# First norm's weight and offset as two more columns of the tokens' transfer, the column table moved to SyncE's queue

### What does this kernel compute?

```python
def _layernorm(x, g, b, eps=1e-05):
    mu = jnp.mean(x, axis=-1, keepdims=True)
    var = jnp.var(x, axis=-1, keepdims=True)
    return (x - mu) * jax.lax.rsqrt(var + eps) * g + b
...
h = _layernorm(x, ln1_g, ln1_b)
x = _attention(h, h, sa_wq, sa_wk, sa_wv, sa_wo, sa_bo) + x      # 16 heads of 64
h = _layernorm(x, ln2_g, ln2_b)
x = _attention(h, cond_emb, ca_wq, ca_wk, ca_wv, ca_wo, ca_bo) + x
h = _layernorm(x, ln3_g, ln3_b)
p = h @ ff_w1 + ff_b1
a, gate = (p[..., :D_FF], p[..., D_FF:])
x = a * gelu(gate) @ ff_w2 + ff_b2 + x
```

### What does the change do?

The array of tokens that the kernel reads gets two more columns, the weight and the offset of the first norm, row by row (row p holds the numbers of feature p). They land in one tile of 130 columns, of which `x` is the first 128. The first norm takes its two scalars from there. The table `cols` is two columns narrower, is loaded on SyncE's queue behind the key mask, and VectorE waits for it ahead of the second norm's `hT`.

```diff
-COLS = [("L0_xattn_ln1_g", 1), ("L0_xattn_ln1_b", 1), ("L0_xattn_ln2_g", 1), ("L0_xattn_ln2_b", 1),
+COLS = [("L0_xattn_ln2_g", 1), ("L0_xattn_ln2_b", 1),
...
-        x, xb = sb("x", [128, D]), sb("xb", [128, D])
+        x_in, xb = sb("x_in", [128, D + 2]), sb("xb", [128, D])
+        x = x_in[:, 0:D]
...
         def load(sp):
-            sp.dma_start(x[:, :], a["x"]).then_inc(sem("x_in"), 16)
+            sp.dma_start(x_in[:, :], a["x"]).then_inc(sem("x_in"), 16)
             sp.dma_start(sa_wq[:, :], a["sa_wq"]).then_inc(sem("sa_wq_in"), 16)
             sp.dma_start(sa_wk[:, :], a["sa_wk"]).then_inc(sem("sa_wk_in"), 16)
             sp.dma_start(sa_wv[:, :], a["sa_wv"]).then_inc(sem("sa_wv_in"), 16)
             sp.dma_start(mask_k[:, :, :], a["mask_k"]).then_inc(sem("mask_k_in"), 16)
+            sp.dma_start(cols[:, :], a["cols"]).then_inc(sem("cols_in"), 16)
             sp.dma_start(ctxa[0][:, :, :], a["ctx"][0]).then_inc(sem("ctx0_in"), 16)
...
         def load_small(act):
             act.dma_start(ident[:, :], a["ident"]).then_inc(sem("ident_in"), 16)
-            act.dma_start(cols[:, :], a["cols"]).then_inc(sem("cols_in"), 16)
...
-            if n == "ln0":
+            if n == "ln1":
                 dve.wait_ge(*upto("cols_in", 16))
...
             dve.wait_ge(*upto("x_in", 16))
-            ln_dve(dve, "ln0", v(0, "ln1_g"), v(0, "ln1_b"))
+            ln_dve(dve, "ln0", x_in[:, D:D + 1], x_in[:, D + 1:D + 2])
```

More of the change, by code:

```diff
@@ L1750, in laid_out @@
         own = {
-            "x": np.concatenate([w("x")[mine], w("x")[mine, 2 * S - SLOT:S]], axis=1).reshape(B * SLOT, D),
+            "x": np.concatenate([np.concatenate([w("x")[mine], w("x")[mine, 2 * S - SLOT:S]], axis=1).reshape(B * SLOT, D),
+                                 w("L0_xattn_ln1_g")[:, None], w("L0_xattn_ln1_b")[:, None]], axis=1),
             "ctx": np.pad(np.concatenate([w("ctx_768")[mine], extra], axis=2).reshape(B, KP, NC, CA),
```

### What does the profiler show before the change?

The page is one execution under the profiler, slowest core; times in us unless marked ns, Lnnn a source line. Parts: engine busy times, 40 slices in busy tenths (PEclk is TensorE's granted clock), DMA queues, the critical chain, the costliest instruction groups (busy, mean ns, idle before and its releaser), DMA issues.

```text
span 206.1 us, 4080 instructions; the slowest of 8 cores (203.8 to 206.1 us)
## 1 busy us (share of the span) xinstructions
PE 187.3 (91%) x1682; PEld 150.9 (73%) x1682; DVE 115.1 (56%) x218; ACT 113.7 (55%) x190; POOL 59.8 (29%) x77
## 2 busy tenths in 40 slices
PE   0298979989999999999999999999998899998894
PEld 0295968768888878888887798488666566776794
DVE  4028865977866747564123244844898794750031
ACT  2025655668778778577896566252312546455532
POOL 7701037895314422422355054121400000000010
PEclk9999999999999999999999999999999999999999
DMA  5999992000000000000000000000000000000000
GB/s 62 300 317 318 186 265 94 2 5 0 2 0 3 0 0 0 3 0 0 0 0 5 0 0 0 3 0 0 5 0 0 3 0 3 3 3 3 3 0 13
DMA packets 3458, 8.25 MB, mean 40 GB/s; under 512 B 784, under 2 KB 1296, under 8 KB 3440
## 3 DMA queue, kind: packets, MB, share of 16 engines
q1 hardware_dynamic: 3152, 7.92, 13.9%
q10 hardware_dynamic: 288, 0.08, 0.2%
HBM read 7.93 MB, written 0.07 MB: 39 GB/s over the span
## 4 chain that ended last, share of the span: by engine, by line
PE 78%; DVE 11%; ACT 4%; DMA 4%; issue 2%; POOL 1%; ACTq 0%; DVEq 0%; POOLq 0%
PE ps L1166 5%; PE ps L1037 5%; PE ps L599 5%; PE ps L606 5%; PE ps L653 5%; PE ps L655 4%; PE ps L600 4%; PE ps L654 4%; PE ps L660 4%; DMA cols<-in_cols 4%; PE ps L518 3%; PE ps L1237 3%; DVE pmax L538 3%; PE ps L348 3%; ACT pT L623 3%; DVE pmax L1071 2%
## 5 line engine op out<-in xcount | busy, mean ns | idle before, releaser
L633 POOL TENSOR_TENSOR p_lo<-pT,p_hi 125x448 fp32r<-125x448 f32 x20 | 23.8, 1191 | 40.9 <-ACT p_hi L629 40.9
L614 ACT ACTIVATE pT<-ps 125x448 f32<-125x448 f32 x48 | 26.2, 545 | 13.6 <-PE ps L606 12.6
L623 ACT ACTIVATE pT<-ps 125x2016 f32<-125x2016 f32 (+1 forms) x12 | 20.0, 1665 | 19.2 <-PE ps L1166 19.2
L629 ACT CAST p_hi<-pT 125x448 fp32r<-125x448 f32 x48 | 27.3, 568 | 1.4
L545 DVE TENSOR_REDUCE pmax<-ps 128x1 f32<-128x500 f32 x30 | 19.9, 675 | 11.7 <-PE ps L518 11.6
L633 DVE TENSOR_TENSOR p_lo<-pT,p_hi 125x448 fp32r<-125x448 f32 x28 | 18.4, 659 | 12.3 <-ACT p_hi L629 11.9
L319 POOL TENSOR_TENSOR rstd<-var,neg_half 128x1 f32<-128x1 f32 x6 | 3.3, 556 | 74.2 <-DVE var L301 74.2
L1071 DVE TENSOR_REDUCE pmax<-ps 112x1 f32<-112x500 f32 x30 | 18.5, 671 | 5.2 <-PE ps L1037 5.1
L599 PE MATMUL ps<-q_lo,c_hi 96*125 96x448 f32 x48 | 18.2, 380 | 0.0
L653 PE MATMUL ps<-p_hi,cv_hi 125*97 125x448 f32 x48 | 17.7, 370 | 0.1
L606 PE MATMUL ps<-q_hi,c_hi 97*125 97x448 f32 x48 | 17.7, 369 | 0.0
(11 more groups left out here) (186 smaller groups left out, 364.5 us busy)
## 6 DMA issues: line engine op xcount, KB each, us to landing
ctxa<-in_ctx SPq DMA_DIRECT2D x2, 594.0 KB, 10.4
full<-in_full SPq DMA_DIRECT2D x1, 541.0 KB, 12.2
sa_wq<-in_sa_wq SPq DMA_DIRECT2D x1, 512.0 KB, 7.5
sa_wk<-in_sa_wk SPq DMA_DIRECT2D x1, 512.0 KB, 8.4
sa_wv<-in_sa_wv SPq DMA_DIRECT2D x1, 512.0 KB, 10.1
sa_wo<-in_sa_wo SPq DMA_DIRECT2D x1, 512.0 KB, 9.8
ca_wq<-in_ca_wq SPq DMA_DIRECT2D x1, 512.0 KB, 13.6
ca_wo<-in_ca_wo SPq DMA_DIRECT2D x1, 512.0 KB, 18.1
```

What stands on the lines that cost most here:

```text
L614: act.activation(pT[g % DEPTH], ps[0:KP, 2 + g % 3, 0:HS], ACT.Exp, scale=scale).then_inc(sem(n + ".p"), 1)
L623: act.activation(pT_step[p % 2][:, 0:ROW_TILES * cols_].rearrange("p (k r x) -> p r k x", k=STEP_CHUNKS, r=ROW_TILES), ps[0:KP, SCORE_BANK ...
L629: act.copy(p_hi[g % DEPTH][:, :], pT[g % DEPTH][:, :]).then_inc(sem("ca0.ph"), 1)
L633: eng.tensor_tensor(p_lo[g % DEPTH][:, :], pT[g % DEPTH][:, :], p_hi[g % DEPTH][:, :].bitcast(F32), ALU.subtract).then_inc(sem("ca0" + sig ...
```

### How fast was the old version?

| | |
|---|---|
| time, median of 3 runs | 208.26 us (208.09 to 209.24) |
| the profiled execution's own time | 207.91 us |
| its span, slowest core (all: 203.8 to 206.1) | 206.1 us |
| TensorE matmul busy | 187.3 us, 91% |
| VectorE busy | 115.1 us, 56% |
| ScalarE busy | 113.7 us, 55% |
| GpSimd busy | 59.8 us, 29% |
| share of the chain that ended last: TensorE, VectorE, transfers | 78%, 11%, 4% |
| moved by DMA | 8.25 MB |
| matmul busy from 0 to 9 us, and from 9 to 13 us | 0.45 us, 3.73 us |

### What happened to the run time?

Faster: a run takes 1.0% less time than it did.

The changed kernel took 206.54 us (median of 4 runs, 206.41 to 206.79) against 208.75 us for the kernel before in the same comparison (4 runs, 208.09 to 209.99): ratio 0.990, 95% interval 0.9863 to 0.9936.

The account below looks back on a forecast made before the run. The first projection was held by the table and sa_wq, the kernel afterwards bound by TensorE and VectorE. From 208.26 us, 0.6 for the wait and 0.1 for earlier sa_wq gave 207.6 us, range 206.9 to 208.4.

Parts of the forecast that it names:

- The wait for the table turns into a wait for sa_wq, and about 0.6 us come off: Kernel start: first projection, no longer held by the table, waits for sa_wq and starts near 8.7 us instead of 9.27.
- The table's rows away from sa_wq bring it in 0.1 us earlier: Kernel start: without the table's small rows beside it, sa_wq may land slightly earlier, estimated at 0.1 us.
- One more issue on SyncE is harmless, and the rest runs shifted: SyncE's queue: context lands near 15.6 us, needed at 20.79, so one or two microseconds' delay has room; later work simply shifts.
- its way to a slower kernel: SyncE's queue: table's 128 small rows delay context and weights, about 209.4 us; chance of over 0.5% slower 0.08.
- 208.26 minus the gain of one core gives the time: Whole kernel: 208.26 us less 0.6 for the wait and 0.1 for sa_wq, about 207.6 us.

### Why was the prediction right in its mechanism and wrong in its time?

**The main cause.** The kernel became faster because its first projection starts earlier on every core, for two reasons. VectorE no longer waits for the table of column vectors: with this alone (the columns travel with the tokens, the table stays where it was) the mean core was 0.57 ± 0.10 us shorter, and the kernel took 207.73 us against 208.22 (12 and 35 runs). And the table's 128 small rows no longer pass beside sa_wq, the weights that are waited for next: putting the same rows back as a transfer that nothing reads made the mean core of the changed kernel 0.31 ± 0.11 us longer, 207.32 us against 206.89; issuing the table only after sa_wq had landed, and not beside it, made the mean core 0.33 ± 0.13 us shorter. Together this is 0.9 us, and the changed kernel's mean core was 0.79 ± 0.11 us shorter than before, in 12 and 22 runs. A rival is that falls of TensorE's clock, which came more often before the change, make up the difference. They make up a small part: without the cores that had one, the whole is 0.68 ± 0.09 us, the removed wait alone 0.44 ± 0.09, and the table's rows 0.33 ± 0.10 and 0.31 ± 0.12.

**The wait for the table turns into a wait for sa_wq, and about 0.6 us come off: right.** The forecast was that without the wait for the table the first projection would wait for sa_wq instead, as the table landed at 8.78 us and sa_wq at 8.65 on the slowest core. After, the scaled tokens were ready at 6.46 us on the slowest core and TensorE began at 7.37, released by sa_wq. From the landing of sa_wq to the projection it took 0.76 us before and 0.13 after, in the mean of the cores. The price held too: 0.57 ± 0.10 us.

**The table's rows away from sa_wq bring it in 0.1 us earlier: this term was mis-sized.** It measured 0.3 us. The forecast named the effect, but its 0.1 us had no duration from a row behind it. That an added, unread transfer of the same 13.5 KB costs this is shown; whether by its 128 rows or by its bytes is not, as 16 rows of the same bytes came out in between. An estimate from the changed kernel's profile: SyncE's queue moved 0.92 MB in 4 us, and at that rate 13.5 KB take 0.06 us, so bytes alone would be a small part of 0.3. Moving the table ahead of sa_wq in the same queue, where it landed by 3.95 us, brought the mean core only 0.43 ± 0.10 us: sa_wq then took 5.70 us to land, no more than with nothing beside it, but was issued 0.47 us later.

**One more issue on SyncE is harmless, and the rest runs shifted: right, but for 0.07 us told next.** The forecast gave the context room for a delay, and as its way to a slower kernel it named a context and weights that come too late, at about 209.4 us. In the mean of the cores the context was issued at 3.49 us before and at 3.88 after, landed at 13.03 and 13.26, and was needed at 19.53 and 18.39; on no core was the room under 4.1 us. (The forecast reckoned 10.4 us to landing, the median of both halves of the context; the first half took 8.7 on that core.) From the second norm's scaled tokens to the end the mean core took 176.39 us before and 176.38 after.

**A small cost that the forecast had at nothing.** It lies between the first scores and the second norm. VectorE began to write the second `hT` 13.77 us behind the first scores in the two kernels that wait for the table ahead of the first `hT`, and 13.82 or 13.83 in the six profiles with the wait ahead of the second, to within 0.01 us on every core, and TensorE's next projection followed 0.07 us later than before. The table had landed long before, at 10.79 us in the mean of the changed kernel and by 14.7 in all six, so this is no wait for the transfer. The wait instruction itself is the likely cause, but the six also share the wider tile of tokens, and no run parts the two.

**208.26 minus the gain of one core gives the time: this step failed too.** The sum moved one core's path and took the rest as fixed. The time is that of the last of eight cores, and which core is last is a draw: the range of sa_wq's landing within one execution is 2 us. In the first comparison, of four runs a side, the median fell by 2.2 us to 206.54, where the mean core was 1.1 us shorter in the two profiles; four runs on either side were too few for a difference of half a per cent. With 12 and 23 runs the median fell by 1.2 us, to 206.89, just under the range. A second draw is TensorE's clock, which can fall late in the kernel: in 24 of 55 runs of the kernel before one or more cores had a mean granted clock of 0.992, in the changed kernel in 2 of 16. Without these runs the medians of the larger comparison are 207.65 and 206.77 us, 0.9 apart, where they were 208.09 and 206.89 with them. So of the 1.2 us about 0.3 belong to the clock. The falls were rarer in every kernel with the columns in the tokens' tile and the wait moved (9 of 60 runs, wherever the table was), and not in the one that only moved the table ahead of sa_wq (5 of 10 runs), although its mean core was 0.43 us shorter too. So they go with something that those kernels share, and not with the place of the table's rows; what it is was not tried and stays open.

**A part was given back in the first profile.** The stretch from the first projection to the first scores was 0.29 us longer after (6.91 against 6.62 us). TensorE's matmuls there begin at one every 0.22 us and go on at one every 0.12, and the moment of that step lay 4.14 us behind the start of the projection before and 4.79 after, in the mean of the cores. In the second profile of the changed kernel it was 4.29 us and the stretch 6.67, so this is scatter and no cost of the change.

### What carries over to other kernels?

A wait that ends 0.13 us after another one is worth that difference and the work between it and the next step (here 0.49 us), and no more, until one asks what the removed transfer did to the other: see what stands in the queues beside the transfer that will be waited for next, and move out of its way what is needed only later. Small vectors that are needed first can ride as extra columns of a tile that must come anyway. And where the time is that of the last of several cores, a forecast should start from the mean of the cores and how they scatter, not from the core that happened to be last in the profile, and a change of half a per cent needs a dozen runs a side.

### What did the runs show of the hardware?

TensorE's clock rose at a different moment on each core of one execution: of the 32 matmuls of the first two projections, 13 to 24 ran at the lower level (421 ns each by the records, against 275) in the kernel before and 15 to 28 in the changed one. We read this as the step from 1.2 to 2.4 GHz; TensorE had done only one transpose before the first projection. The windows over these first microseconds show a granted clock of 1.00 all the same: the clock records of a core begin with the rise (at 12.32 us on core 0 of the kernel before, within 0.1 us of the step in the matmuls), and some cores have none. Here the matmuls' own durations are the row to read. The page "TensorE: Matmul & The Clock Gate" of the Trainium skill, section "What's actually happening", calls the number of slow matmuls run-variable, and the trace agrees, with this spread.

The clock can also fall late in the kernel. It did on one core of the kernel before with its table loaded ahead of sa_wq on SyncE's queue; TensorE's windows on that core (columns: stretch, length, PE busy and matmuls, granted clock, DMA share, GB/s), and then a neighbour's:

```profile
158.00:160.00 2.00, 1.66 (x5) 1.00 0.00 0
160.00:161.00 1.00, 0.89 (x6) 0.73 0.00 0
161.00:162.00 1.00, 1.00 (x16) 0.50 0.06 16
162.00:163.00 1.00, 1.00 (x20) 0.50 0.00 0
163.00:164.00 1.00, 1.00 (x32) 0.57 0.00 0
164.00:166.00 2.00, 2.00 (x43) 1.00 0.00 0
```

```profile
158.00:160.00 2.00, 1.66 (x4) 1.00 0.00 0
160.00:161.00 1.00, 1.00 (x25) 1.00 0.00 0
161.00:162.00 1.00, 1.00 (x41) 1.00 0.08 16
```

At 0.50, which is 1.2 GHz, the next 24 matmuls took 2.05 us; on the neighbour, at 2.4 GHz, the same 24 took 1.14 (timeline of the two cores: start us, us, what):

```profile
160.78 2.05 PE L1166 MATMUL ps<-q_bd,k_t 32*125 32x168 f32 x24
```

```profile
160.16 1.14 PE L1166 MATMUL ps<-q_bd,k_t 32*125 32x168 f32 x24
```

Both cores had just been through a thin stretch (5 and 4 matmuls in 2 us, scores of the second layer's cross-attention); the clock fell on one only, and what decides between them no run shows. The span behind the second norm was 177.9 us on this core and 176.3 to 176.5 on the other seven, so this fall cost 1.5 us, more than the change brings to the mean core (0.79). It came on the core that was already last: its stretch from the first projection to the first scores was 7.56 us, against 6.12 to 6.99 on the other seven. The runs show the same: in the kernel before, a core with a fall was 2.6 us longer in the mean than one without over 33 runs on one chip, and 2.3 us over 22 on another, more than the 1.5 us of this one fall. That would fit falls which come mostly on cores that are late already.
